# A gated cross-attention block in float32: batch 0's first mask row on ScalarE's queue, batch 1's first context block prepared ahead of the attention, another order of the FFN

## What was changed

In the first plan a step "MR" is put in behind the last maximum chunk, at which ScalarE issues the load of batch 0's mask row into the first stack; SyncE no longer issues it at "T". The first six pieces of batch 1's preparation (two transpositions of the first context block, its two key products of two pieces each) leave group 0's side work and go around "T". The wait for the last stores of the attention moves from GpSimd's end of the first block to SyncE's start of the FFN block. In the FFN, batch 0's `h` stays in float32 and is not split; the second weights are widened to float32 for it. Both first `widen` come before the projection, `narrow` of batches 0 and 1 is divided in halves around a transposition, the last batch's normalisation moves to GpSimd, and GpSimd adds the second bias later than before.

```diff
@@ -121,7 +121,7 @@
         table.setdefault((g, slot), []).append(step)
 
     if b + 1 < B:
-        steps = pieces(b + 1)
+        steps = pieces(b + 1)[0 if b else EARLY_PIECES:]
         cut = steps.index(("J", b + 1, job(b + 1, "cT", 0, 2), 0))
         for g, part in ((0, steps[:cut]), (1, steps[cut:])):
             for n, step in enumerate(part):
@@ -153,6 +153,10 @@
     return table
 
 
+
+EARLY_PIECES = pieces(1).index(("J", 1, job(1, "v", 0, 0), 0))
+
+
 def group_plan(b, g, side):
 
     gi = b * NG + g
@@ -204,8 +208,9 @@
         steps.append(("C", 0, m))
         while beside and n >= 2 and (len(todo) - rest - len(beside)) * (MC - 8) < (n - 1) * (len(todo) - rest):
             steps.append(beside.pop(0))
-    steps.append(("T", 0))
-    return steps
+    steps.append(("MR",))
+    early = pieces(1)[:EARLY_PIECES]
+    return steps + early[:-2] + [("T", 0)] + early[-2:]
 
 
 PLAN = [first_plan()] + [sum((group_plan(b, g, side_work(b)) for g in range(NG)), []) for b in range(B)]
@@ -541,10 +546,6 @@
                             load_mask(b, n + 2)
                         elif b and b + 1 < B:
                             load_mask(b + 1, n + 2 - len(M_PIECES))
-                    elif step == ("T", 0):
-
-                        sp.wait_ge(max_scored, MC)
-                        load_mask_row(0, 0)
                     elif step == ("S", 0, 1, 0):
                         sp.wait_ge(scored, UNIT[step] + 1)
                         load_stack(0, 3)
@@ -680,8 +681,6 @@
                         for t in range(QT):
                             last = nc.gpsimd.tensor_tensor(x3[:, a, t, :], x3[:, a, t, :], w["bo"][:, :], ALU.add)
                         last.then_inc(xb_ready, 1)
-                for stored in out_stored:
-                    pool.wait_ge(stored, B * NG // 2 * 32)
 
             @block.scalar
             def _(act):
@@ -762,6 +761,12 @@
                     elif kind == "F":
                         act.wait_ge(v_weights_in, 4 * 16)
                         nc.scalar.activation(w["gate"][:, :], w["gate"][:, :], ACT.Tanh).then_inc(gates_ready, 1)
+                    elif kind == "MR":
+
+                        act.wait_ge(max_scored, MC)
+                        act.wait_ge(row_out, 16)
+                        act.dma_start(kst[0][MASK_ROW:MASK_ROW + 1, :, :],
+                                      maskrow_d[0:1, 0:SK].rearrange("a (h c) -> a h c", h=1).to_broadcast([1, HG, SK])).then_inc(stack_in[0], 16)
                     elif kind == "MK":
                         for qt in range(QT):
                             act.dma_start(m0[qt // 2][:, qt % 2, :], mask[0, qt * P:(qt + 1) * P, :]).then_inc(m_first[qt], 16)
@@ -1013,6 +1018,9 @@
                             released(0, j - len(FIRST_BANKS))
                     elif j:
                         released(b, j - 1)
+                    elif b == 1:
+                        for a in range(len(JOBS[0]) - len(FIRST_BANKS), len(JOBS[0])):
+                            released(0, a)
                     else:
                         released(b - 1, len(JOBS[b - 1]) - 1)
 
@@ -1204,6 +1204,9 @@
         xT, xrest = sb("xT3", [P, 2, PARTS, DC, S], BF16), sb("xrest3", [P, DC, S])
         hT, h, hrest = sb("hT3", [P, 2, PARTS, FC, S], BF16), sb("h3", [P, RING_H, S]), sb("hrest3", [P, RING_H, S])
         y = sb("y3", [P, 2, QT, D])
+
+        whole = hT[:, 0, :, :, :].rearrange("p a f s -> p (a f s)").bitcast(F32)
+        h0, w2f = whole[:, 0:FC * S].rearrange("p (f s) -> p f s", f=FC), whole[:, FC * S:FC * S + FC * D]
         ps_y = es.enter_context(nc.psum_tensor("ps_y", [P, 2, S], F32))
         ps_t = es.enter_context(nc.psum_tensor("ps_xt", [P, DC, S], F32))
         ps_h = es.enter_context(nc.psum_tensor("ps_h", [P, RING_H, S], F32))
@@ -1221,6 +1225,8 @@
         with nc.Block() as block:
             @block.sync
             def _(sp):
+                for stored in w["out_stored"]:
+                    sp.wait_ge(stored, B * NG // 2 * 32)
                 sp.dma_start(sums[:, :], sums_d[LAST, :, :].rearrange("h s -> (h s)").rearrange("(p c) -> p c", p=P)).then_inc(sums_in, 16)
                 for g in range(NG):
                     src = heads_d[LAST * NG + g, :, :].rearrange("(h e) s -> h e s", e=2 * DH)[:, 0:DH, :]
@@ -1246,14 +1252,22 @@
                         last = nc.gpsimd.tensor_tensor(xb[:, b, t, :], x1[b][:, t, :], b2_s[:, :], ALU.add)
                     last.then_inc(xb2_ready, 1)
 
-                add_b2(0)
                 pool.wait_ge(x_in, 16)
                 for t in range(QT):
                     last = nc.gpsimd.tensor_tensor(x1_last[:, t, :], x1_last[:, t, :], bo_s[:, :], ALU.add)
                 last.then_inc(xb_ready, 1)
-                for b in range(1, B):
+
+                pool.wait_ge(h_lo, FC)
+                for b in range(LAST):
                     add_b2(b)
-                for b in range(B):
+                pool.wait_ge(rstd_ready, 1)
+                for t in range(QT):
+                    nc.gpsimd.tensor_scalar(xn_last[:, t, :], x1_last[:, t, :], mean_var[:, t, 0:1], rstd[:, t, 1:2],
+                                            ALU.subtract, ALU.mult).then_inc(xn_ready, 1)
+                add_b2(LAST)
+                store(0)
+                store(1)
+                for b in range(2, B):
                     store(b)
                 for stored in y_out:
                     pool.wait_ge(stored, B // 2 * 16)
@@ -1273,31 +1287,38 @@
                         act.wait_ge(x_rest, b * DC + c + 1)
                         nc.scalar.activation(xT[:, b % 2, 1, c, :], xrest[:, c, :], ACT.Copy).then_inc(x_mid, 1)
 
-                def round_mid(n):
-                    b, f = n // FC, n % FC
+                def round_mid(b, f):
+                    n = (b - 1) * FC + f
                     act.wait_ge(h_rest, n + 1)
                     nc.scalar.activation(hT[:, b % 2, 1, f, :], hrest[:, f % RING_H, :], ACT.Copy).then_inc(h_mid, 1)
 
-                split_xT(0)
-                for b in range(B):
-                    if b + 1 < B:
-                        split_xT(b + 1)
+                def gelu(b):
                     if b >= 2:
 
                         act.wait_ge(added, (b - 1) * QT)
                     for f in range(FC):
-                        n = b * FC + f
-                        act.wait_ge(hidden, n + 1)
+                        n = (b - 1) * FC + f
+                        act.wait_ge(hidden, b * FC + f + 1)
                         if n >= RING_H:
                             act.wait_ge(h_rest, n - RING_H + 1)
-                        nc.scalar.activation(h[:, f % RING_H, :], ps_h[:, f % RING_H, :], ACT.Gelu, bias=b1_s[:, f:f + 1],
+                        dst = h[:, f % RING_H, :] if b else h0[:, f, :]
+                        nc.scalar.activation(dst, ps_h[:, f % RING_H, :], ACT.Gelu, bias=b1_s[:, f:f + 1],
                                              scale=w["a1"][:, f:f + 1]).then_inc(gelu_ready, 1)
-                        if f:
-                            round_mid(n - 1)
-                    round_mid(b * FC + FC - 1)
-                    if b == 1:
-                        act.wait_ge(var_ready, 1)
-                        nc.scalar.activation(rstd[:, :, 0], rstd[:, :, 0], ACT.Sqrt).then_inc(std_ready, 1)
+                        if b and f:
+                            round_mid(b, f - 1)
+                    if b:
+                        round_mid(b, FC - 1)
+
+                split_xT(0)
+                split_xT(1)
+                gelu(0)
+                nc.scalar.activation(w2f, w["w2T"].rearrange("p f d -> p (f d)"), ACT.Copy).then_inc(w2_ready, 1)
+                gelu(1)
+                act.wait_ge(var_ready, 1)
+                nc.scalar.activation(rstd[:, :, 0], rstd[:, :, 0], ACT.Sqrt).then_inc(std_ready, 1)
+                for b in range(2, B):
+                    split_xT(b)
+                    gelu(b)
 
             @block.vector
             def _(v):
@@ -1320,10 +1341,7 @@
                     for t in range(QT):
                         nc.vector.bn_aggr(mean_var[:, t, :], stats[:, t, :]).then_inc(ln_step, 1)
                     v.wait_ge(ln_step, 2 * QT)
-                    layernorm_scales(nc, v, mean_var, rstd, var_ready, std_ready, ln_step, 2 * QT + 1, 0)
-                    for t in range(QT):
-                        nc.vector.tensor_scalar(xn_last[:, t, :], x1_last[:, t, :], mean_var[:, t, 0:1], rstd[:, t, 1:2],
-                                                ALU.subtract, ALU.mult).then_inc(xn_ready, 1)
+                    nc.vector.tensor_scalar(rstd[:, :, 0], mean_var[:, :, 1], LN_EPS, None, ALU.add).then_inc(var_ready, 1)
 
                 def split_xT(b):
                     if b:
@@ -1335,34 +1353,33 @@
...
@@ -1371,24 +1388,29 @@
                 split_xT(0)
                 v.wait_ge(sums_in, 16)
                 nc.vector.reciprocal(recips[:, :], sums[:, :]).then_inc(recips_ready, 1)
```

(87 more changed lines are left out.)

## The program it belongs to

```python
# x (4, 512, 256), context (4, 1601, 256), mask (4, 512, 1601); 16 heads of 16; float32
def block(x, ctx, mask, g_attn, g_ffn, ...):
    n = layernorm(x)
    Q, K, V = heads(n @ Wq + bq), heads(ctx @ Wk + bk), heads(ctx @ Wv + bv)
    e = where(mask == 0, -1e9, Q @ K.T / 4)
    x = x + tanh(g_attn) * (merge(softmax(e) @ V) @ Wo + bo)
    n = layernorm(x)
    h = gelu(n @ binarize(w1).T + b1)           # 256 -> 1024; binarize: mean(|w|) of a row * sign(w)
    return x + tanh(g_ffn) * (h @ binarize(w2).T + b2)
```

## The kernel as it stood

| what | value |
|---|---|
| time, median of 3 (lowest to highest) | 1003.76 us (1002.39 to 1007.85) |
| the profiled execution: its own time, its span | 1004.57 us, 1002.8 us |
| TensorE / VectorE / ScalarE / GpSimd busy | 87% / 71% / 57% / 27% of the span |
| TensorE's granted clock, mean | 0.944 of full speed |
| last maximum chunk of group 0 read by VectorE | 79.3 us |
| maxima's transposition on TensorE | 81.8 us |
| last value product of the attention begins | 876.3 us |
| last product of the FFN ends | 997.3 us |
| context transposition (L1034), mean of one, 8 to a full block | 339 ns |
| key product (L1050), mean of one instruction, 8 to a full block | 533 ns |

### One profiled run, no edit

One profiled execution on the slowest core, in us unless ns is written; L12 is line 12 of the kernel. 1 busy time (PEld: TensorE's weight loads), 2 busy tenths in 40 slices (PEclk: granted clock), 3 DMA queues, 4 the chain that ended last, 5 costly groups with the idle time before them and its releaser, 6 DMA issues. The chain is left out here.

```text
span 1002.8 us, 16053 instructions
## 1 busy us (share of the span) xinstructions
PE 872.5 (87%) x4883; PEld 364.5 (36%) x4960; DVE 714.3 (71%) x2488; ACT 567.0 (57%) x1044; POOL 274.0 (27%) x340
## 2 busy tenths in 40 slices
PE   5790799899995899999988999999888999868887
PEld 3440344333332343333333433333222323334556
DVE  3781588678884687788856877888678872469673
ACT  3210455667763456677655666767575777747440
POOL 9372432432101344231024344110001052060100
PEclk9895899999997999999989999999998999979999
DMA  7474632115705321148053110660703300020001
GB/s 268 109 185 102 128 111 80 47 47 118 134 1 115 117 66 56 56 95 141 18 116 116 34 43 7 124 127 2 187 5 85 123 11 13 1 76 1 23 22 43
DMA packets 49871, 78.97 MB, mean 79 GB/s; under 512 B 12493, under 2 KB 39249, under 8 KB 48337
## 3 DMA queue, kind: packets, MB, share of 16 engines
q1 hardware_dynamic: 43696, 66.15, 28.0%
q0 software_dynamic: 2368, 6.43, 1.9%
q10 hardware_dynamic: 3712, 5.23, 1.7%
HBM read 58.04 MB, written 19.55 MB: 77 GB/s over the span
## 5 line engine op out<-in xcount | busy, mean ns | idle before, releaser
L797 DVE CUSTOM_DVE_ANT_0 junk<-ps,bias 128x401 bf16<-128x401 f32 (+1 forms) x1024 | 533.3, 573 | 168.1 <-PE ps L1106 164.3
L755 ACT ACTIVATE probs<-ps 128x512 f32<-128x512 f32 (+1 forms) x832 | 447.9, 600 | 273.6 <-PE ps L1129 236.7
L1106 PE MATMUL ps<-kst,qst 112*128 112x401 bf16 (+1 forms) x1024 | 348.4, 346 | 24.1 <-DVE cmax L797 17.7
L1129 PE MATMUL ps<-qst,kst 128*128 128x512 bf16 (+1 forms) x759 | 289.8, 387 | 41.7 <-DMA kst<-maskrow_d 22.8
L1146 PE MATMUL ps<-probs,vals 128*32 128x512 f32 (+1 forms) x1664 | 224.2, 611 | 3.0 <-ACT probs L755 3.0
L1106 PEld LDWEIGHTS ps<-kst,qst 112*128 112x128 bf16 x1024 | 100.7, 99 | 309.4 <-DVE cmax L797 249.9
L1129 PEld LDWEIGHTS ps<-qst,kst 128*128 128x128 bf16 (+1 forms) x832 | 83.7, 101 | 132.5 <-issue 47.1
L797 DVE DVE_READ_ACCUMULATOR2_ANT cmax<- 128x1 f32 x1024 | 84.5, 83 | 0.0
L621 POOL TENSOR_SCALAR kp<-kf 128x512 bf16<-128x512 f32 (+1 forms) x31 | 41.1, 1327 | 158.4 <-ACT kf L729 126.0
L632 POOL DMA_DIRECT2D heads_d<-outs x16 | 10.2, 635 | 214.2 <-DVE outs L812 214.2
L1146 PEld LDWEIGHTS ps<-probs,vals 128*32 128x32 f32 (+1 forms) x1664 | 32.9, 108 | 61.5 <-issue 41.3
(11 more groups left out here) (149 smaller groups left out, 645.4 us busy)
## 6 DMA issues: line engine op xcount, KB each, us to landing
kst<-kparts_d SPq DMA_DIRECT2D x30, 400.2 KB
kparts_d<-kp SPq DMA_DIRECT2D x108, 64.0 KB
qst<-qparts_d SPq DMA_DIRECT2D x96, 64.0 KB, 4.2
kst<-kparts_d SPq DMA_DIRECT2D x30, 200.1 KB
c_s<-in_ctx_dram SPq DMA_DIRECT2D x11, 512.0 KB, 4.5
m_s<-in_mask_BxSxS_ik_dram SPq DMA_DIRECT2D x12, 401.0 KB, 5.1
m_s<-in_mask_BxSxS_ik_dram SPq DMA_DIRECT2D x12, 399.5 KB, 5.4
heads_d<-outs POOLq DMA_DIRECT2D x16, 256.0 KB, 2.5
```

The source lines that it names most:

```text
L755: nc.scalar.activation(probs[0:r, tile % PR, h, :], ps[0:r, BANK_S + n % RING_S, :], ACT.Exp, scale=SCALE).then_inc(exps, 1)
L797: nc.vector.tensor_tensor_reduce(junk[:, n % RING_C, 0:cn], ps[:, BANK_C + n % RING_C, 0:cn], bias[:, b % 2, qt, c0:c0 + cn], 1.0, LOWEST, ...
L1106: nc.tensor.matmul(ps[:, BANK_C + n % RING_C, 0:cn], qst[g][0:MAX_ROW, h, qt * P:(qt + 1) * P], kst[g][0:MAX_ROW, h, c0:c0 + cn], start=Tr ...
L1129: last = nc.tensor.matmul(ps[0:r, bank, :], kst[g][:, h, kt * P:kt * P + r], qst[g][:, h, :], start=True, stop=not mixed)
```

## Expected

The prediction took TensorE to limit the attention once it starts earlier, and VectorE's splitting to pace the FFN's first half. 17 us (attention's start), 3 (FFN's opening) and 9 (FFN's order) sum to 29 us, about 975 us, range 965 to 987.

## Timing with the edit

Run time went down by 1.4%.

| | before | after |
|---|---|---|
| time, median | 1005.81 us (1002.39 to 1009.73, 4 runs) | 992.79 us (991.70 to 994.00, 4 runs) |
| ratio, 95% interval | | 0.986 (0.9825 to 0.9895) |
| profiled execution: its own time, its span | 1004.57, 1002.8 us | 992.19, 990.4 us |
| first exponential of the attention starts | 105.44 us | 92.54 us |
| group 0's output kept (VectorE's copy starts) | 173.85 us | 178.16 us |

The kernel is 13.0 us (1.4%) faster, where 29 were forecast; 992.79 us lies above the range of 965 to 987. A change of under 2% counts as the same here, to which the forecast gave a chance of 0.03. The four lower lines tell where to look: the attention starts 12.9 us earlier and ends 1.25 us later, and all of the gain arises in the FFN.

The account below looks back on a forecast made before the run.

Parts of the forecast that it names:

- The start of the attention: Before the first score: with batch 0's mask row on ScalarE's queue, the start moves from about 105 to 93 us, 12 us.
- TensorE limits the attention after that, so these 17 us stay: In the attention after its earlier start: TensorE is the limit, so the front's 17 us last.
- scores made ahead: At the attention's start: scores already waiting in their banks, 1 us of gain.
- The early pieces: Before the first score: eight transposes and four key products fill TensorE's idle time, about 6 us, counted as 4 us.
- The FFN's opening: At the FFN's start: TensorE waits 6.9 us for the block; moving the wait for the last stores takes 3 us off.
- The FFN's order: In the FFN: TensorE's new order, with VectorE's remaining splits hidden under neighbouring products, takes 9 us off.
- The float32 product: In the FFN: batch 0's second product costs TensorE 32 times 0.45 us (3.6 us for eight), against 10.8 us.
- GpSimd's later bias additions: In the FFN: these additions take back some of the 9 us; no size of their own given.

## Afterwards

### Why the prediction was wrong: the attention's earlier start did not last through its first group

The main cause: the change gained 13.0 us (1005.81 to 992.79 us) because its FFN is shorter, and the 12.9 us by which the attention starts earlier were lost again within the attention's first group, in a wait for a mask load that SyncE issued behind other transfers. With the front undone and the FFN changed, the kernel took 994.4 us. With the front kept and SyncE's transfers in another order it took 972.8 us: the mask went ahead of 12 stores and of a stack load that is needed a group later, and GpSimd's writing of the ones beside the values came earlier, which alone brought nothing (995.9 us).

- **The start of the attention: right.** The forecast said that the first exponential would be held by the stores of batch 0's split parts, and move from about 105 to 93 us. It moved from 105.44 to 92.54 us, released by just these stores.
- **"TensorE limits the attention after that, so these 17 us stay": the step that failed.** The 17 us were 12 us of earlier start, 4 us of products moved into TensorE's idle time and 1 us of scores made ahead. In the first group TensorE is not the limit once it starts earlier. Batch 1's mask comes in eight pieces through two buffers, VectorE converts them in its list between the maxima, and SyncE loads a piece only in its own turn. The third piece was issued at 113.63 us (115.80 before the change) and converted at 126.98 us after a wait of 13.22 us (124.02 before, after 2.45 us). VectorE's chunks stopped, TensorE was busy for 11.56 us from 105 to 130 us instead of 22.76, and the first group, which took 68.4 us from its first exponential to its output, took 85.6: the output came 4.3 us later than before. The waits of 1.2 to 2.5 us for mask pieces in the trace before were the sign: they showed a chain of loads with almost no slack, of which the forecast took no notice.
- **The early pieces: 4 us forecast as a gain, a cost of some 5 us.** The two transpositions and two key products of batch 1 moved into TensorE's idle stretch ahead of the first score as forecast. (Their 6 us of TensorE come to 7.0 by the means that the forecast used, and they took 9.7 us there: the key products ran at a granted clock of 0.50, that is at 1.2 GHz.) But their split keys make 12 stores, and these took 9.67 us of SyncE's issue ahead of the last stack and the mask. Without the early pieces the kernel took 987.7 us; the wait for the third mask piece was then still 9.97 us, behind the last stack. With stores and stack behind mask pieces, the early pieces kept and the ones earlier, the wait was gone and the first group's output came at 157.5 instead of 178.2 us. There the gain of the front is there in full, and above the 17 us forecast: 21.6 us against the kernel with the changed FFN alone (994.4 less 972.8), of which 18.4 are there at the first group's output (175.94 less 157.52); where the rest arises was not followed.
- **The FFN's opening: 3 us forecast, 0.8 measured.** From the start of the attention's last value product to the first transposition it took 8.0 us before (876.33 to 884.34) and 7.2 after (877.58 to 884.77). The wait for the stores left GpSimd's end, and between its last issue and the opening 4.6 us became 3.0 (881.72 to 884.77); the last value product itself, after the same 3.0 us of idle time, took 1.94 instead of 1.06 us.
- **The FFN's order: 9 us forecast, 12.8 measured** (from the first transposition to the end of the last product: 112.98 us before, 100.20 after). The float32 product cost what was forecast, 14.1 us for 32 products of batch 0, and lies on the chain; VectorE's split is gone for batch 0 and hidden for batch 1 behind the projection and that product. The forecast's terms leave out one gain: before, two sets of 48 second products, one of batch 0 and one of batch 1, came behind waits of 4.85 and 2.53 us and took 6.92 and 7.08 us at a mean granted clock of 0.77 and 0.76, against 5.40 us at 1.00 for the others. The forecast set the float32 product against 10.8 us, where batch 0's second product had taken 12.3; with batch 1's, this is 3.2 us of gain that it did not count. GpSimd's later bias additions, for which the forecast took a part off, are done at 927 us for the first three batches and at 936 us for the last, and hold nothing up.
- **The sum.** 12.8 and 0.8 us from the FFN, less 1.25 us by which the attention ends later, make the 12.4 us between the two spans (1002.8 and 990.4 us). That the FFN's two terms come to 13.6 us, near the 12 forecast, is luck: one was too large and the other too small.

The attention's first group ends 4.3 us later than before, the second 2.6, the third 2.7, the fourth 0.8 us earlier, and the last value product starts 1.25 us later; what made these differences was not followed.

### What to carry to other kernels

When one wait is taken away, walk the next consumers of the same in-order queue, not only the busiest engine: an engine that starts 13 us earlier gains nothing if the queue that feeds it does not. What a step adds is also counted in transfers issued: here two small products on idle TensorE put 12 stores ahead of a load that VectorE needed next. Order an issuing engine's transfers by when they are needed; a load that is needed a group later goes behind those that are needed now, and look which small urgent transfer it meets there: with the last stack behind the mask loads and no early pieces, a score waited 4.29 us, most likely for maxima whose transfer was issued during the stack's.

### What the runs showed of the hardware

The issue of the same 12 stores of 64 KB each took SyncE 9.67 us in the changed kernel, where they come behind one stack load of 1.6 MB, and 14.91 us behind two. It took 7.00 us where two mask loads stood between that one stack and the stores, but there these two loads took 5.11 us to issue, against 0.91 behind the stores in the changed kernel. So an issue took longest right behind a stack load; that the transfers still queued hold it up is the reading that fits, not shown apart. A mask piece of 400 KB landed about 5 us after its issue in the median, and 14.5 us after it behind the last stack.

A small transfer on another engine's queue does not wait for SyncE's turn: ScalarE issued the mask row at 76.22 us, in the middle of SyncE's issue of 24 stores (65.29 to 85.02 us), and the first score started at 89.45 us, before the stores of the last query parts had landed. It may still be held up by the transfers of others: with the last stack moved behind the mask loads, 12 KB of maxima, issued by ScalarE at 147.65 us while the DMA engines were full with that stack, came ahead of a score that started only at 161.35 us. The Trainium skill says in "DMA: Bandwidth & Descriptors", section "Issuing engines are not separate DMA queues", that transfers from several engines run on the same 16 DMA engines and interleave, and that issuing from several saves only the time of issue, "usually small relative to the DMA itself". The full DMA share of that stretch (1.09 and 0.97) agrees with the sharing; the issue was not small here (9.67 us for the 12 stores), and the order of the transfers decided 20 us.

In the first group TensorE's clock went with its idle time: from 105 to 130 us it was busy for 11.56 us at a mean granted clock of 0.77 in the changed kernel, and for 22.04 us at 0.93 in the one with the transfers in another order. Levels of 1.2 and 2.4 GHz mix in such a mean.
